# All 16 dense chunks of a slot in its first eight steps, two a step, with four chunk buffers

**Profile.** One profiled execution on the slowest core, in us unless ns is written; L12 is line 12 of the kernel. 1 busy time (PEld: TensorE's weight loads), 2 busy tenths in 40 slices (PEclk: granted clock), 3 DMA queues, 4 the chain that ended last, 5 costly groups with the idle time before them and its releaser, 6 DMA issues.

```text
span 2506.5 us, 50507 instructions
## 1 busy us (share of the span) xinstructions
PE 2006.9 (80%) x14856; PEld 1853.5 (74%) x14856; DVE 1842.5 (74%) x4230; ACT 991.2 (40%) x3062; POOL 1751.6 (70%) x1805
## 2 busy tenths in 40 slices
PE   3678885888888888888888878888888888878576
PEld 2577775788788777778788777778787777778455
DVE  6676776787777887787777878777777877774435
ACT  1133442444444443444444443344444443344332
POOL 4777777777777777777777777777777777771015
PEclk7898887898998888888998888898988888999678
DMA  8922222222222222222222222222222222221020
GB/s 163 255 60 61 67 67 61 68 61 66 67 67 66 66 67 61 67 61 66 67 67 65 66 66 61 67 61 62 62 61 62 59 61 61 61 63 55 27 94 29
DMA packets 224927, 175.14 MB, mean 70 GB/s; under 512 B 151061, under 2 KB 188522, under 8 KB 224860
## 3 DMA queue, kind: packets, MB, share of 16 engines
q0 software_dynamic: 58112, 119.47, 16.8%
q1 hardware_dynamic: 166748, 54.84, 9.3%
HBM read 144.72 MB, written 30.18 MB: 70 GB/s over the span
## 4 chain that ended last, share of the span: by engine, by line
POOL 63%; issue 22%; PE 8%; DVE 4%; ACT 1%; DMA 1%; POOLq 1%; DVEq 0%; SPq 0%; ACTq 0%
POOL got L870 62%; POOL sorted_rows L853 1%; PE Y L1749 1%; DVE made L1052 1%; PE Z L1687 1%; PE Y L1700 1%; PE DGB L1588 1%; PE Z L1729 1%; PE N L1816 1%; PE N L1729 1%; PE N L1798 1%; ACT prob L1528 0%; DVE got L1142 0%; PE DGB L1639 0%; PE DGB L1734 0%
## 5 line engine op out<-in xcount | busy, mean ns | idle before, releaser
L870 POOL DMA_INDIRECT got<-patches,rank x1728 | 1677.6, 971 | 549.8 <-issue 526.0
L1052 DVE TENSOR_TENSOR made<-TW,tent 128x1152 f32<-128x1152 f32 x512 | 692.4, 1353 | 99.0 <-PE DGB L1588 88.5
L1588 PE MATMUL DGB<-ident,made 128*128 128x128 f32 x4608 | 678.4, 299 | 25.7 <-issue 10.8
L1588 PEld LDWEIGHTS DGB<-ident,made 128*128 128x128 f32 x4608 | 597.3, 157 | 41.7 <-issue 26.8
L1464 ACT ACTIVATE hid<-Z,b 128x128 f32<-128x128 f32 x1024 | 287.6, 371 | 216.3 <-PE Z L1687 215.7
L1639 PE MATMUL DGB<-ident,got 128*128 128x128 f32 x1728 | 280.1, 319 | 103.2 <-DVE got L1142 101.7
L1639 PEld LDWEIGHTS DGB<-ident,got 128*128 128x128 f32 x1728 | 235.3, 165 | 127.9 <-DVE got L1142 61.9
L1142 DVE TENSOR_TENSOR got<-got,TW 128x1152 f32<-128x1152 f32 x192 | 258.2, 1345 | 34.5 <-DMA got<-patches,rank 34.5
L1700 PE MATMUL Y<-w,hid 128*128 128x128 f32 x2048 | 275.8, 278 | 7.6 <-DVE acc L1226 3.9
L1687 PE MATMUL Z<-xt_m,w 128*128 128x128 f32 x2048 | 274.5, 281 | 0.5 <-ACT xt_m L1446 0.5
L1700 PEld LDWEIGHTS Y<-w,hid 128*128 128x128 f32 x2048 | 254.4, 193 | 18.1 <-issue 9.3
(11 more groups left out here) (278 smaller groups left out, 2607.2 us busy)
## 6 DMA issues: line engine op xcount, KB each, us to landing
got<-patches,rank POOLq DMA_INDIRECT x1728
vwin<-vpad SPq DMA_DIRECT2D x320, 40.0 KB
patches<-arena SPq DMA_DIRECT2D x92, 96.0 KB
sorted_rows<-KT SPq DMA_DIRECT2D x8, 645.0 KB, 7.5
w<-in_L_ffn_w SPq DMA_DIRECT2D x2, 2048.0 KB
patches<-w SPq DMA_DIRECT2D x24, 128.0 KB, 3.7
vpad<-vt SPq DMA_DIRECT2D x128, 16.0 KB
out<-rec SPq DMA_DIRECT2D x32, 64.0 KB
```

The costliest lines, as they stand in the source:

```text
L870: pool.indirect_dma_start(out=got[:, q, j * PATCH:(j + 1) * PATCH], out_offset=None, in_=patches[0:(q + 1) * PATCHES, :] if first else tab ...
L1052: v.tensor_tensor(made[:, n % MADE, :].rearrange("p (k y x) -> p k y x", k=K, y=CHUNK), weighed.rearrange("p (k y) -> p k y", k=K)[:, :, c ...
L1588: ins = pe.matmul(DGB[:, n % 2 * P:(n % 2 + 1) * P], made[:, n % MADE, k * P:(k + 1) * P], ident[:, :], is_transpose=True, start=(k == 0), ...
```

**Starting point.**

| | before |
|---|---|
| median of three runs | 2510.05 us |
| profiled execution: its time / span | 2508.32 / 2506.5 us |
| TensorE busy | 2006.9 us (80%) |
| VectorE busy | 1842.5 us (74%) |
| ScalarE busy | 991.2 us (40%) |
| GpSimd busy | 1751.6 us (70%) |
| gathers of GpSimd (L870) | x1728, 1677.6 us busy, 971 ns each; the first starts at 25.2 us, the last at 2263.5 us |
| chain that ended last | GpSimd 63%, issue 22%, TensorE 8%, VectorE 4% |
| chunks made by VectorE (L1052) | x512, 692.4 us busy, 1353 ns each |
| mixes by VectorE (L1142) | x192; the last starts at 2276.3 us |
| mean granted TensorE clock | 0.871 |

**Computes.**

```python
px = ww + deform[..., 0]; py = hh + deform[..., 1]
x0 = jnp.floor(px); y0 = jnp.floor(py)
wx1 = px - x0; wx0 = 1.0 - wx1; wy1 = py - y0; wy0 = 1.0 - wy1
samp = (gather(y0, x0) * (wy0 * wx0)[..., None] + gather(y0, x0 + 1) * (wy0 * wx1)[..., None]
        + gather(y0 + 1, x0) * (wy1 * wx0)[..., None] + gather(y0 + 1, x0 + 1) * (wy1 * wx1)[..., None])
out = jnp.einsum('bhwgkc,bhwgk->bhwgc', samp, weights)     # G, C, K = 8, 32, 9
...
x = x + conv0(_ln_c(x)); t = t + ffn0(_ln_t(t)); x = x + attention(_ln_c(x)); t = t + ffn1(_ln_t(t))
```

**Modification.** The 16 chunks of a slot are made and summed two a step in steps 0 to 7; steps 8 to 14 have none, and step 15 makes the first two chunks of the next tile where it made one. `made` has four buffers where it had two. The tent of the second group is formed in step 0 (before: 2), the copy of the values is taken in step 2 (before: 3), and the second group is weighed just ahead of its first chunk, in step 3 (before: 7). In the last slot, which had two chunks a step from step 8 to 11, the same new order holds. The steps of the mixes stay. Other lines of the diff generalise the sizes with values that stay as they were.

```diff
-MADE = 2
+MADE = 4
...
-        dense_s = Steps(sem("dense_s"), "s0 now s1 s2 s3 s4 s5 s6 s7")
+        dense_s = Steps(sem("dense_s"), "s0 s1 now " + " ".join(f"s{n}" for n in range(2, CHUNKED // 2)))
...
+                def chunks(s):
+                    a, b = (2 * s, 2 * s + 2) if final or s < 8 else (s + 8, s + 9)
+                    return range(min(a, CHUNKED), min(b, CHUNKED))
...
+                def make(n):
+                    if n in (CHUNKS, 2 * CHUNKS):
+                        dense("weigh", i, n // CHUNKS)
+                    dense("make", i, n)
+
                 def flow(s):
...
+                    if s == 0:
+                        dense("apart", i, 1)
                     if s == 2:
-                        dense("apart", i, 1)
-                    if s == 3:
                         dense("now", i, None, i + TB - 1 if val else last)
-                    if s == 7:
-                        dense("weigh", i, 1)
...
                     if s == 15 and not final:
                         dense("weigh", i + 1, 0)
                         places("blend", i + 1)
-                    if final and 7 <= s <= 10:
-                        dense("make", i, 2 * s - 6)
-                        dense("make", i, 2 * s - 5)
-                    elif s < 15 and not (final and s > 10):
-                        dense("make", i, s + 1)
-                    elif not final:
                         dense("make", i + 1, 0)
+                        dense("make", i + 1, 1)
+                    elif s < 15:
+                        for n in chunks(s + 1):
+                            make(n)
                     if s in at:
                         conv("mix", i, at.index(s))
+                    mine = list(chunks(s))
                     if s - 1 in at:
-                        conv("gather", i, at.index(s - 1), (s if s <= 8 else min(16, 2 * s - 8)) if final else s)
-                    if final and 8 <= s <= 11:
-                        dense("sum", i, 2 * s - 8, mixed)
-                        dense("sum", i, 2 * s - 7)
-                        dense("copy", i, s - 4)
-                    elif s < 8 or not final:
-                        dense("sum", i, s, mixed)
-                        if s % 2:
-                            dense("copy", i, s // 2)
+                        conv("gather", i, at.index(s - 1), mine[0] if mine else CHUNKED)
+                    for k, n in enumerate(mine):
+                        dense("sum", i, n, None if k else freed_by(s))
+                        if n % 2:
+                            dense("copy", i, n // 2)
```

More of the change, by code:

```diff
@@ L48 @@
 GJ = DG * K
-QJ = K
+KD = 0
+POINTS_OF = [K] * NQ
+DENSE_OF = [K, K]
+DENSE_AT = [0, K]
+BLOCK_OF = [0, 1]
 CHUNK = P // W
 CHUNKS = H // CHUNK
+CHUNKED = len(DENSE_OF) * CHUNKS
 DC = (G - DG) * C
@@ L182, in build @@
         rank = sb("rank", [P, SRING, GJ], U32)
-        spot = sb("spot", [P, SRING, 3, 2 * K])
+        spot = sb("spot", [P, SRING, 3, sum(DENSE_OF)])
         mv_p = sb("mv_p", [P, NT, 2])
         rs_p = sb("rs_p", [P, NT])
-        got = sb("got", [P, NQ, QJ * PATCH])
-        tent = [sb(f"tent{g}", [P, 2, K, W]) for g in range(2)]
+        got = sb("got", [P, NQ, K * PATCH])
+        tent = [sb(f"tent{g}", [P, 2, n, W]) for g, n in enumerate(DENSE_OF)]
         made = sb("made", [P, MADE, K * P])
-        spread = sb("spread", [P, 2 * CHUNKS, P])
+        spread = sb("spread", [P, CHUNKED, P])
         v_dense = sb("v_dense", [P, NT, DC])
@@ L302, in build @@
         tokens_out = sem("tokens_out")
-        got_q = [Landed(sem(f"got_{q}"), QJ, ahead=0) for q in range(NQ)]
+        got_q = [Landed(sem(f"got_{q}"), POINTS_OF[q], ahead=0) for q in range(NQ)]
         setup = sem("setup")
@@ L314, in build @@
         place_t = Steps(sem("place_t"), "xT offs")
[L315 to L318, removed]
-        dense_s = Steps(sem("dense_s"), "s0 now s1 s2 s3 s4 s5 s6 s7")
-        look_t = Steps(sem("look_t"), "A B")
+        tent_v = [Steps(sem(f"tent{g}_v"), "apart weigh") for g in range(len(DENSE_OF))]
+        tent_s = [Steps(sem(f"tent{g}_s"), "abs tent") for g in range(len(DENSE_OF))]
+        dense_v = Steps(sem("dense_v"), " ".join(f"m{n}" for n in range(CHUNKED)))
+        dense_t = Steps(sem("dense_t"), " ".join(f"k{n}" for n in range(CHUNKED)))
+        dense_s = Steps(sem("dense_s"), "s0 s1 now " + " ".join(f"s{n}" for n in range(2, CHUNKED // 2)))
+        look_t = Steps(sem("look_t"), " ".join("ABC"[:len(DENSE_OF)]))
         look_s = Steps(sem("look_s"), "out")
@@ L366, in slot, with freed_by @@
                 at = MIXED if not final else (1, 4, 6, 9, 11, 13)
+                def chunks(s):
+                    a, b = (2 * s, 2 * s + 2) if final or s < 8 else (s + 8, s + 9)
+                    return range(min(a, CHUNKED), min(b, CHUNKED))
+                def freed_by(s):
+                    return (conv_s.done(f"c{NQ - 1}", i - 1) if s == 0 else
+                            conv_s.done(f"c{at.index(s - 2)}", i) if s - 2 in at else None)
+                def make(n):
+                    if n in (CHUNKS, 2 * CHUNKS):
+                        dense("weigh", i, n // CHUNKS)
+                    dense("make", i, n)
                 def flow(s):
-                    mixed = (conv_s.done(f"c{NQ - 1}", i - 1) if s == 0 else
-                             conv_s.done(f"c{at.index(s - 2)}", i) if s - 2 in at else None)
+                    if s == 0:
+                        dense("apart", i, 1)
                     if s == 2:
-                        dense("apart", i, 1)
-                    if s == 3:
                         dense("now", i, None, i + TB - 1 if val else last)
-                    if s == 7:
-                        dense("weigh", i, 1)
+                    if s == 4 and len(DENSE_OF) > 2:
+                        dense("apart", i, 2)
                     if s == 10 and not final:
@@ L381, in flow @@
                         places("blend", i + 1)
-                    if final and 7 <= s <= 10:
-                        dense("make", i, 2 * s - 6)
-                        dense("make", i, 2 * s - 5)
-                    elif s < 15 and not (final and s > 10):
-                        dense("make", i, s + 1)
-                    elif not final:
                         dense("make", i + 1, 0)
+                        dense("make", i + 1, 1)
+                    elif s < 15:
+                        for n in chunks(s + 1):
+                            make(n)
                     if s in at:
                         conv("mix", i, at.index(s))
+                    mine = list(chunks(s))
                     if s - 1 in at:
-                        conv("gather", i, at.index(s - 1), (s if s <= 8 else min(16, 2 * s - 8)) if final else s)
-                    if final and 8 <= s <= 11:
-                        dense("sum", i, 2 * s - 8, mixed)
-                        dense("sum", i, 2 * s - 7)
-                        dense("copy", i, s - 4)
-                    elif s < 8 or not final:
-                        dense("sum", i, s, mixed)
-                        if s % 2:
-                            dense("copy", i, s // 2)
+                        conv("gather", i, at.index(s - 1), mine[0] if mine else CHUNKED)
[3 more added lines that the diff above has]
+                            dense("copy", i, n // 2)
                     if s - 1 in at:
-                        conv("copy", i, at.index(s - 1), (s if s < 8 else min(15, 2 * s - 7)) if final else s)
+                        conv("copy", i, at.index(s - 1), mine[-1] if mine else CHUNKED - 1)
                 def first_half(e):
@@ L727, in _ @@
                   for q in range(CORNERS)],
-                (ow_d[0:DC, :], out_w[DG * C:G * C, :]), (ow_d[DC:DC + 1, :], out_b.unsqueeze(0)),
+                (ow_d[0:DC, :], out_w[G * C - DC:G * C, :]), (ow_d[DC:DC + 1, :], out_b.unsqueeze(0)),
                 (rows[:, :], bproj.unsqueeze(0)),
@@ L867, in gather @@
                         scatter_row(t - 5)
-                    for j in range(QJ):
-                        at = q * QJ + j
+                    for j in range(POINTS_OF[q]):
+                        at = q * K + j
                         pool.indirect_dma_start(
@@ L923, in values @@
                     v.tensor_tensor(v_dense[:, bass.ds(t, 1), :].rearrange("p o f -> p (o f)"),
-                                    CV[:, P + DG * C:P + VW], vb[:, DG * C:VW], ALU.add).then_inc(*s("dense"))
+                                    CV[:, P + VW - DC:P + VW], vb[:, VW - DC:VW], ALU.add).then_inc(*s("dense"))
             def places(part, t, before=None):
@@ L990, in places @@
                     v.wait_ge(*d("rank", t))
-                    v.tensor_scalar(sp3[:, 0:2, :], p2[:, :, GJ:GK], 1.0, None, ALU.mult).then_inc(*s("spot"))
-                    v.tensor_scalar(sp3[:, 2:3, :], osb[:, 3 * GK + GJ:4 * GK].unsqueeze(1), 1.0, None,
```

(62 more changed lines are left out.)

**Forecast.** GpSimd's gathers, about 70 us a tile, were taken as the bound; a slot's 65.7 + 7.7 + 1.3 - 9.2 + 3 = 68.5 us stayed under it, so only the last slot added 1 to 2 us: 2511.5 us, range 2503 to 2541.

**Effect.** Change in run time: +0.9%.

The kernel after takes 2530.55 us (median of seven runs, 2527.54 to 2539.08) against 2510.43 us (eight runs) before: ratio 1.009, 95% interval 1.0076 to 1.0105, slower by 20 us.

The account below looks back on a forecast made before the run.

Parts of the forecast that it names:

- the rival: Experts' half gives back only half of 9.2 us, or its clock falls: 71 us a slot, 2540 us; slower, chance 0.36.
- GpSimd bounds the kernel before, and only what exceeds its pace counts: Over the stretch changed, GpSimd's gathers take about 70 us a tile; only slot work of VectorE and TensorE exceeding 70 counts.
- the other engines need 65.7 us of a slot: VectorE and TensorE need about 65.7 of 70 us a slot; VectorE waits about 4.3 us in step 14.
- VectorE's first half grows by 7.7 us for six more chunks: Six more chunks of about 1.3 us each go into VectorE's half of the slot, 7.7 us.
- the first half grows by that and no more: In the first half of a slot, the sum counted only VectorE's 7.7 us for six more chunks.
- The sum: A middle slot: 65.7 + 7.7 + 1.3 - 9.2 + 3 = 68.5 us, still under 70, so the middle stays as it is.
- the experts' half gives back 6.2 us and step 15 takes 1.3 us: Eight sums, 9.2 us, leave the experts' half, some 3 us of that lost; one more chunk in step 15 adds 1.3 us.
- the last slot costs 1 to 2 us more: In the last slot, which no gather holds, first half grows 7.7 us, second shrinks about 6 us: 1 to 2 us more.
- a faster end could come from the last slot, by 5 us, or from shorter gathers: Only the last slot, worth 5 us alone, or shorter gathers could make it faster; chance of over 0.2% faster 0.16.

**Why the prediction was half right: the rival way came true.**

The prediction gave 2511.5 us as likeliest, a range of 2503 to 2541 us, and 0.36 to slower by over 0.2%; 2530.55 us is inside the range, but on the side of the rival.

The main cause: a slot of VectorE and TensorE takes 71.5 us after the change, more than the 70.3 us at which GpSimd's gathers paced it, because the first half of the slot became 9.8 us longer and the rest only 4.8 us shorter. Both are counted from what these engines need in the kernel before when GpSimd does not hold them, 66.6 us a slot. Part of the growth is that TensorE comes late to the seam, the place at the end of step 7 where the first half meets the experts. With nothing changed but the place of the last two chunk sums in TensorE's list (and of their copy in ScalarE's), the kernel took 2482.7 us, 48 us less than the kernel after; below it is called the reordered kernel.

The table has the means of 25 slots in us, counted from the end of `rank`, the VectorE instruction that ends the slot before. The routing, VectorE's choice of the experts and their gates for each pixel, is the last thing in the half that TensorE waits for; VectorE's half ends with the last instruction that it has in step 7.

| kernel | routing ready | VectorE's half ends | first expert product | whole slot |
|---|---|---|---|---|
| before | 26.03 | 29.43 | 29.81 | 70.31 |
| before, one gather in nine left out | 26.12 | 29.48 | 30.30 | 66.58 |
| after | 35.31 | 36.84 | 40.05 | 71.50 |
| after, the last two sums first (reordered) | 35.36 | 36.85 | 37.20 | 69.49 |

- **That GpSimd bounds the kernel before, and only what exceeds its pace counts: right.** With one gather in nine left out the kernel took 2367.9 us; with the last four chunks in steps 6 to 9, one a step, a slot was at GpSimd's pace again and the kernel took 2508.6 us, as before.
- **That the other engines need 65.7 us of a slot: 0.9 us too low.** Without GpSimd's hold the slot measured 66.6 us. The 65.7 us were the slot less one wait, from a round 70 us where the mean is 70.3 us; that accounts for 0.3 us of the 0.9.
- **That VectorE's first half grows by 7.7 us for six more chunks: about right.** VectorE's own end moved from 29.5 to 36.8 us after the slot's start, 7.4 us.
- **That the first half grows by that and no more: this step failed.** The sum had no term for TensorE's being late at the seam. Its lag behind VectorE went from 0.8 to 3.2 us, 2.4 us a slot. What TensorE waits for is not the end of VectorE's half but the routing, and that came 9.2 us later, as seven more chunks stand ahead of it: the six of the half, and the one that VectorE had made behind it. Then TensorE still has the sum of a mix and two chunk sums to do ahead of the experts, though the two chunks had been ready: in the slot at 1,223 us their sums stood behind the turn of the gates, which waited 2.71 us, and behind nine products that took 2.18 us at 1.2 GHz (1.15 us for as many at 2.4 GHz). The wait and the slow products are in the kernel before as well, with one chunk sum behind them; the later routing and the second sum are what the change added. The Trainium skill, TensorE: Matmul & The Clock Gate, "Part 2: What happens when you issue a matmul", says that matmuls stay in program order and only weight loads are pulled ahead; the trace agrees, as the two sums began 4.7 us after their chunks were made.
- **That the experts' half gives back 6.2 us and step 15 takes 1.3 us: right in sum.** Together 4.9 us was forecast and 4.8 us measured (36.3 to 31.5 us); the two were not measured apart. TensorE's spare time beside the experts was not the weak point, and the clock did not fall: between 1200 and 1900 us its mean granted value is 0.93 after and 0.89 before.
- **The sum.** Forecast 65.7 + 7.7 + 1.3 - 6.2 = 68.5 us. Measured 66.58 + 7.36 + 2.39 - 4.83 = 71.50 us, each term from the second and third rows of the table. The missing lag of 2.4 us and the base of 0.9 us are what carried it over 70 us.
- **That the last slot costs 1 to 2 us more: wrong in sign.** From the last `rank` to the last mix it was 4.6 us quicker. Four buffers alone, with the chunks where they were, gave 5.8 us (2501.1 against 2507.0 us): in the last slot of the kernel before VectorE had waited 2.4, 3.5 and 2.3 us for TensorE to free a buffer, in steps 7 to 10, and with four buffers these waits are gone.
- **The rival, 71 us a slot and 2540 us: its slot was right, its reason wrong.** It expected the loss beside the experts, or from a lower clock, and neither happened; that its 71 us fit the measured 71.5 us is luck. Its loss of 30 us in the slots was measured too (29.6 us); its time was too high since some 8 us came back behind the last `rank`.
- **That a faster end could come from the last slot, by 5 us, or from shorter gathers: borne out, with the larger of the two left without a price.** Four buffers alone gained 5.8 us, in the last slot. The reordered kernel is 27.5 us faster than the kernel before, and GpSimd's own pace is no constant: its mean gather took 957 ns there and 971 ns before, which over 1,728 gathers is 24 us.

Not settled: how the growth of VectorE's half and the lag of TensorE trade off one by one. The run with four chunks placed later removed part of both; the run with the sums first removed only the lag and was enough. The kernel before, with its own chunk sum moved ahead of the wait, was not timed, so how much of the 48 us the change had cost and how much the reorder adds to it is open.

**What to carry to other kernels.**

When work moves from one part of a loop to another, add it up for each engine in both parts, and then look at the border between them: which value the other engine waits for last, what stands ahead of it, and what of that engine's own work is queued behind the wait. A sum of the limiting engine's durations leaves out that lag, here 2.4 us a slot, and with a forecast slack of 1.5 us in 70 it decided the sign. A long wait on one engine does not say where the time is lost: VectorE waited 238.9 us for the products of queries and keys, and computing these ahead of the experts moved the wait and left the time at 2530.9 us; moving ready work of the late engine ahead of its own wait gained 48 us. And when a change has a resource and a placement in one, test them apart: here four buffers gained 5.8 us alone, and the new placement lost 26 to 29 us against them.

**What the runs showed of the hardware that was not expected.**

The length of GpSimd's gather depends on what VectorE does when it starts. Most take 0.94 us. In the timeline of the kernel before, these two do not:

```profile
1200.63 1.22 DVE L1318 TENSOR_TENSOR turns<-QT,heads 128x1024 f32<-128x1024 f32 x1
1200.95 1.72 POOL L870 DMA_INDIRECT got<-patches,rank  x1 [0.30 <-issue]
...
1218.98 0.99 DVE L1343 TENSOR_TENSOR prob<-prob,soft 128x800 f32<-128x800 f32 x1
1219.28 1.51 POOL L870 DMA_INDIRECT got<-patches,rank  x1 [0.30 <-issue]
```

Both begin while VectorE multiplies two operands in SBUF, and both end 0.82 us after that operation. In the whole kernel before, all 29 gathers that began within the first of these multiplications (`turns`) took over 1.0 us. Of the 725 that began within a chunk or a mix, where one operand is in PSUM, none did. In the reordered kernel the gather at 1194.55 us began 0.12 us ahead of the same multiplication and kept 0.94 us:

```profile
1194.55 0.94 POOL L885 DMA_INDIRECT got<-patches,rank  x1 [0.30 <-issue]
1194.67 1.22 DVE L1336 TENSOR_TENSOR turns<-QT,heads 128x1024 f32<-128x1024 f32 x1
```

The Trainium skill, SBUF — State Buffer, "SBUF: two separate sides", says that VectorE and GpSimd share a pair of ports as an exclusive lock: whichever starts first, a VectorE operation with two SBUF inputs or a GpSimd operation that reads SBUF, as a gather reads its `rank`, has it for its whole length, and the other is blocked. The first case agrees with the rows of the kernel before. The other case does not: the multiplication that began behind the gather neither waited nor took longer than its 1.22 us elsewhere, and the measurement decides.

Over the whole span 105 gathers of the kernel before took over 1.05 us, and 53 of the reordered kernel. What all gathers take beyond 0.944 us, their usual length, adds up to 47.7 us before and 24.8 us there, and that is nearly all of the step from 971 to 957 ns a gather, with no edit to GpSimd or to those multiplications. That two loops of almost the same pace meet more or less often by their phase is the likely reason, but it is argued: no run here moved the phase alone.
